# The sum of norms moved ahead of the rotated sum, and its inversion ahead of two copies, in three steps of a feed-forward pipeline

## The diff under test

In steps one to three (`EARLY_NORMS`), VectorE does the sum and the clip of tile `s` ahead of the rotated sum of tile `s - 1` instead of behind it, and ScalarE inverts the norms of tile `s` ahead of the copies of the turned queries and keys of tile `s - 1` instead of behind them. Steps four to nine keep their order. No instruction is added or left out.

```diff
+EARLY_NORMS = 3
...
@@ scalar engine, step s @@
                 if s >= 2:
                     keep_probs(s - 2, 0)
                     keep_probs(s - 2, 1)
+                if s <= EARLY_NORMS:
+                    invert_norms(s)
                 keep_q(s - 1)
                 keep_k(s - 1)
                 if s >= 3:
                     square_mid(s - 3)
-                invert_norms(s)
+                if s > EARLY_NORMS:
+                    invert_norms(s)
                 if s >= 3:
                     root_mid(s - 3)
...
@@ vector engine, step s @@
             for s in range(1, TILES):
+                if s <= EARLY_NORMS:
+                    sum_norms(s)
                 add_turned(s - 1)
                 if s >= 4:
                     gated_hidden(s - 4)
                 if s >= 3:
                     add_out(s - 3)
-                sum_norms(s)
+                if s > EARLY_NORMS:
+                    sum_norms(s)
                 if s == 1:
                     add_biases()
```

## The program it belongs to

```python
def _layer(x, wqkv, qs, ksc, wo, lg, lb, w1, b1, w2, b2):
    h = shift_token(x)
    q, k, v = jnp.split(h @ wqkv, 3, axis=-1)       # 8 heads of 64
    q, k, v = (to_heads(q), to_heads(k), to_heads(v))
    q = l2norm(q) * qs                              # t / norm(t) per token and head
    k = l2norm(k) * ksc
    q, k = rotary_xpos(q, k)                        # t * cos * s + rotate_half(t) * sin * s
    o = local_attention(q, k, v)                    # windows of 64, with the one before
    o = o.transpose(0, 2, 1, 3).reshape(b, n, INNER)
    x = x + o @ wo
    h = shift_token(x)
    mu = h.mean(-1, keepdims=True)
    var = h.var(-1, keepdims=True)
    h = (h - mu) / jnp.sqrt(var + 1e-05) * lg + lb
    a, g = jnp.split(h @ w1 + b1, 2, axis=-1)
    return x + (a * gelu(g)) @ w2 + b2
```

## Baseline

| what | value |
|---|---|
| time, median of 3 runs | 286.97 us (284.23 to 287.71) |
| the profiled execution: time, span of its slowest core | 283.55 us, 281.8 us |
| spans of the 8 cores | 278.3 to 281.8 us |
| busy share of the span: PE, DVE, ACT, POOL | 90%, 80%, 70%, 15% |
| the chain that ended last, by engine | DVE 43%, PE 34%, ACT 10%, issue 7%, DMA 3% |

### Its profile

One profiled execution on the slowest core, in us unless ns is written; L12 is line 12 of the kernel. 1 busy time (PEld: TensorE's weight loads), 2 busy tenths in 40 slices (PEclk: granted clock), 3 DMA queues, 4 the chain that ended last, 5 costly groups with the idle time before them and its releaser, 6 DMA issues.

```text
span 281.8 us, 6204 instructions; the slowest of 8 cores (278.3 to 281.8 us)
## 1 busy us (share of the span) xinstructions
PE 253.1 (90%) x2365; PEld 135.4 (48%) x2365; DVE 225.1 (80%) x375; ACT 196.1 (70%) x399; POOL 42.4 (15%) x81
## 2 busy tenths in 40 slices
PE   8796979899998999999888988898999999989975
PEld 3451122222222223233443645776777777768854
DVE  4456999999999999910168888899999999997652
ACT  2165017789998989988645352796887978848883
POOL 3000010110101101090002033113033031230000
PEclk9898999999999999999999799999999999999999
DMA  5338130071444510000005101000011010110000
GB/s 139 113 117 254 53 104 9 15 243 46 138 70 107 143 47 2 22 7 8 0 0 129 26 0 40 2 0 3 2 38 40 1 40 2 38 41 2 0 22 24
DMA packets 13956, 14.70 MB, mean 52 GB/s; under 512 B 3097, under 2 KB 10945, under 8 KB 13921
## 3 DMA queue, kind: packets, MB, share of 16 engines
q1 hardware_dynamic: 13063, 14.04, 18.2%
q10 hardware_dynamic: 864, 0.27, 0.4%
HBM read 8.44 MB, written 2.85 MB: 40 GB/s over the span
## 4 chain that ended last, share of the span: by engine, by line
DVE 43%; PE 34%; ACT 10%; issue 7%; DMA 3%; ACTq 1%; POOL 0%; DVEq 0%; POOLq 0%
DVE half_max L1474 26%; PE big L703 5%; PE big L690 3%; DMA bias<-in_biases 3%; DVE top L1596 2%; PE big L885 2%; PE big L931 2%; PE big L833 2%; PE big L862 2%; DVE norms L1546 2%; DVE turned L1578 2%; PE big L656 2%; PE big L585 2%; PE big L980 1%; ACT probs L1184 1%
## 5 line engine op out<-in xcount | busy, mean ns | idle before, releaser
L1474 DVE TENSOR_REDUCE half_max<-big 128x2 f32<-128x1024 f32 x80 | 91.6, 1215 | 1.6 <-PE big L647 1.6
L1184 ACT ACTIVATE probs<-big 128x512 f32<-128x512 f32 (+1 forms) x160 | 79.9, 557 | 12.0 <-PE big L690 10.0
L690 PE MATMUL big<-q_stack,k_stack 51*128 51x512 bf16 (+1 forms) x256 | 46.9, 287 | 2.5 <-DMA q_stack<-max_rows 2.0
L647 PE MATMUL big<-k_stack,q_stack 48*128 48x512 bf16 x160 | 40.9, 389 | 4.6 <-DVE half_max L1474 3.7
L703 PE MATMUL big<-probs,v_slots 128*16 128x290 f32 x512 | 43.3, 412 | 0.3 <-ACT probs L1184 0.2
L400 POOL TENSOR_TENSOR turn_sin<-unit,table 128x512 f32<-128x512 f32 x19 | 24.7, 1317 | 100.5 <-DVE unit L1567 100.5
L690 PEld LDWEIGHTS big<-q_stack,k_stack 51*128 51x128 bf16 x256 | 14.3, 94 | 35.4 <-ACT probs L1184 31.0
L833 PE MATMUL big<-wqkv,x_in 128*128 128x512 f32 x40 | 19.2, 603 | 1.8 <-DVE unit L1567 1.4
L656 PE MATMUL big<-identity_bf 128*128 128x512 bf16 x61 | 20.0, 413 | 0.8 <-DVE sim_probs L1602 0.7
L703 PEld LDWEIGHTS big<-probs,v_slots 128*16 128x16 f32 x512 | 8.6, 94 | 23.7 <-issue 19.7
L647 PEld LDWEIGHTS big<-k_stack,q_stack 48*128 48x128 bf16 x160 | 9.1, 93 | 14.4 <-DVE half_max L1474 9.9
(11 more groups left out here) (187 smaller groups left out, 456.7 us busy)
## 6 DMA issues: line engine op xcount, KB each, us to landing
v_mix<-v_aug SPq DMA_DIRECT2D x20, 130.0 KB, 2.4
wqkv<-in_L_ffn_wqkv SPq DMA_DIRECT2D x2, 768.0 KB
k_stack<-k_rows SPq DMA_DIRECT2D x14, 96.0 KB
q_stack<-q_rows SPq DMA_DIRECT2D x14, 60.0 KB
k_rows<-parts SPq DMA_DIRECT2D x2, 384.0 KB, 3.4
w<-in_L_ffn_w SPq DMA_DIRECT2D x1, 682.0 KB
rope<-in_rope SPq DMA_DIRECT2D x1, 640.0 KB
x_tok<-in_x SPq DMA_DIRECT2D x2, 256.0 KB, 5.4
```

The costliest lines, as they stand in the source:

```text
L647: mm = nc.tensor.matmul(ring[t % 2][:, a, :], q_stack[rows, p, q * P:(q + 1) * P], k_stack[rows, p, half * CH:(half + 1) * CH], start=True ...
L690: mm = nc.tensor.matmul(ps_score[at % BANKS][:, cols], k_stack[rows, p, kt * P:(kt + 1) * P], q_stack[rows, p, own], start=True, stop=True)
L1184: nc.scalar.activation(dst, src, ACT.Exp, scale=ATT_SCALE).then_inc(bank_read, 1)
L1474: nc.vector.tensor_reduce(half_max[:, p % 2, half, :, q], ring[t % 2][:, :, :], AX.X, ALU.max).then_inc(ring_read, 1)
```

## A guess before measuring

The prediction took no engine as full and a ring across VectorE, TensorE and ScalarE as the bound in steps one to three. Delays of 1.4 + 1.85 + 2.0 = 5.3 us led to 292.3 us, range 289.3 to 295.6.

## Timing with the edit

Slower: a run takes 3.5% more time than it did.

| | before | after |
|---|---|---|
| time, median of 6 runs each | 286.05 us | 295.8 us |
| ratio, 95% interval | 1 | 1.0354 (1.0317 to 1.039) |
| profiled execution: time, span of its slowest core | 283.55, 281.8 us | 295.94, 294.1 us |
| spans of the 8 cores | 278.3 to 281.8 us | 288.2 to 294.1 us |
| mean granted TensorE clock of the cores | 0.979 to 0.997 | 0.957 to 0.982 |

The kernel is slower by 3.5%, some 10 us. The predicted 292.3 us had the direction and about half of the size; the measured time lies just above the range. The medians take in every run, the ratio compares the fast runs alone, without one slow run before (295.94 us) and one after (296.7 us).

A forecast was written before the change was run, and what follows sets the result against it.

The forecast's parts named there:

- the ring: Feed-forward steps one to three: VectorE's rotated sum, TensorE transposes, ScalarE copies, TensorE similarities, VectorE row maximum, next tile; claimed to set the pace.
- The removed wait: VectorE's 1.03 us wait for inverted norms in step two, claimed off the critical cycle, with some 0.4 us of slack between.
- Sum and clip enter the ring: Sum of norms (1.21 us) and clip (0.17) precede the rotated sum; waits for squares add 0.87 in step two, 1.24 in three.
- The order costs 1.4 us in step one, 1.85 in step two and 2.0 in step three, 5.3 in all: Delay claimed per step from moving sum and clip ahead, less slack in steps two and three, nearly all reaching the end.
- TensorE's longer pauses may lower its clock and add some: Steps one to three: longer TensorE idle times might reduce its clock and add time; no size given.
- The inversion ahead of the copies costs nothing: ScalarE in steps one to three: inverting norms first claimed to cost 0, as copies wait for late transposes anyway.
- Steps four on keep their pace: Later steps keep their order, each starting from the maximum before, so nearly all of 5.3 us was expected at the end.

## Afterwards

### Why the direction was right and the size too small

The change costs 10 us for two reasons of about equal size, and the first makes the second. The sum of norms and its clip, with a wait for the squares ahead of them, were put between the cosine product and the rotated sum, and the rotated sum is what TensorE's next work waits for. So the ring of rotated sum, transposes, copies, similarities and row maximum came later in each of the three steps, 4.8 us in all on a core whose clock stayed at 1.00. And TensorE, waiting for the sum, stood idle 2.50 and 2.44 us ahead of two groups of transposes; its granted clock fell to 0.50, and the 32 similarity matmuls of the ring took 1.98 us instead of 1.10. With filler matmuls in those pauses, and the order otherwise as changed, those matmuls took 1.10 us again on all eight cores, and the kernel took 290.0 us, 1.0196 of before in place of 1.0354: about 4.5 us were the clock.

- *The removed wait lies beside the ring.* Right. VectorE's 1.03 us for the inverted norms of step two went away, and the time got no shorter: VectorE then waited 3.38 us at the row maximum for the similarities, and with fillers, on a core at full clock, still 1.83 us.
- *Sum and clip enter the ring, and in steps two and three the squares are not there.* Right in kind. After the change the sum waited 0.90 us for them in step two, where the prediction had 0.87. In step three it waited 1.56 us on a core at full clock (1.24 predicted; 2.26 on the slowest core): once the similarities are what the maximum waits for, the matmuls of the values and the next projection, which come behind them on TensorE, come later against the maximum than before. ScalarE's copy of heads waits for these (it started 3.40 us behind the maximum, 3.11 before), and exponentials and squares stand behind that copy.
- *The order costs 1.4 us in step one, 1.85 in step two and 2.0 in step three, 5.3 in all.* Measured at full clock: 0.87 + 1.56 + 2.38 = 4.8. That the sum came so close is in part luck, as too much in steps one and two and too little in step three nearly cancel. Step one was overrated because it was read from a core whose clock was low there: its maximum was waiting 0.65 us for similarities that took 1.47 us. On cores at full clock VectorE reached the maximum without idle time, and that slack of about half a microsecond (0.56 us on core 6 of the kernel before) had to come off first.
- *TensorE's longer pauses may lower its clock and add some.* This is the step that failed. It was named and left without a price, and it was worth as much as the order, some 4.5 us. The trace of before had what a price needed: in step one TensorE had paused for 1.40 us and then done a projection and 24 small matmuls (L954), behind that the granted clock was low on that core, and there the similarities took 1.47 us instead of 1.10 and the transposes 1.30 instead of 1.09. The same happened on three of the other seven cores, where the transposes took up to 1.97 us. A pause of over 2 us more in each of steps two and three should have been priced as another such stretch each. As an estimate, transposes, masks and similarities of 1.06, 0.59 and 1.10 us at twice their length add at most 2.75 us a step, 5.5 in both. Measured were 2.9 to 5.6 us: the stretch from the first maximum to the sum of norms of step four took 32.99 to 35.72 us on the eight cores with the change, and 30.10 to 30.14 with fillers.

TensorE in step one of the kernel before, slowest core:

```profile
153.14 1.96 PE L833 MATMUL big<-wqkv,x_in 128*128 128x512 f32 x4 [1.40 <-DVE unit L1567]
154.93 2.45 PE L954 MATMUL big<-small,w 128*128 128x1 f32 x24
...
157.73 1.30 PE L862 MATMUL big<-identity,turned 128*128 128x128 f32 x8
...
161.09 1.47 PE L885 MATMUL big<-k_t,q_t 64*64 64x128 f32 x32
```

A window of that core (granted clock, third from the end, 0.81):

```profile
160.00:165.00 5.00, 4.47 (x39) 2.06 (x37) 4.08 (x6) 0.11 (x1) 2.48 (x2) 0.81 0.00 0
```

- *The inversion ahead of the copies costs nothing.* Right within the change: with the early sum alone the ratio was 1.0352 (1.0288 to 1.0415), the same as with both, and in step two the inversion ended at 171.46 us, after which ScalarE still waited 1.34 us for the transposes. By itself it is not free. With the early inversion alone the kernel took 289.75 us (1.0183), since the copies then wait for the clip, and TensorE 1.94 us for the key copy (0.94 before).
- *Steps four on keep their pace.* Right: from the sum of norms of step four to the end it was 93.1 us before and 93.5 after, and nothing was won back.

The parts are no sum: the early inversion alone costs 1.8%, the early sum alone 3.5%, and both together 3.5%, because with the early sum the clip is there well ahead of the transposes, and the inversion runs while ScalarE waits for them.

### What to carry over

An idle wait of one engine is worth removing only where its end sets the ring's next step; ask what the instruction that gets moved up will stand in front of, and whether its input is there by then. When a reordering makes TensorE wait longer inside a ring, price the clock as well: take the lengths of the same matmuls from a stretch of the trace with a low granted clock, and count the difference as what each new pause can cost. Read slack from a core whose clock was full in that stretch.

### What the runs showed of the hardware

The clock fell behind pauses between which TensorE still worked. On the slowest core after the change it stood idle for 2.50 us, turned eight blocks in 1.06 us, stood idle for 0.94 us, and then did the two mask matmuls in 1.01 us (0.59 before) and the similarities in 1.98 (1.10), with a granted clock of 0.50 from 175 to 180 us; it was back at about 1.00 in the window from 180 to 185 us, after a stretch of unbroken work. The Trainium skill ("TensorE: Matmul & The Clock Gate", section "What's actually happening") says that the throttled state is the default and that activity releases it; the trace agrees with both directions, as these lengths nearly doubled behind the pauses and were short again behind the unbroken work. How often it happened differed from core to core of one execution: the mean clocks after the change go from 0.957 to 0.982 and the spans from 294.1 to 288.2 us, and the time is that of the slowest. Filler matmuls of 512 columns, 21 in all ahead of the transposes of three steps beyond the two that were there and 3 ahead of a similarity, whose results nobody reads, gave 4.5 us back.
